# Experts: the normalised input of the routing made by ScalarE instead of VectorE

## What was changed

In the routing of the experts VectorE no longer computes (X - mean) * rstd with four instructions of 128x128. It computes nmr = -mean * rstd once for the four tiles (128x4), and ScalarE makes each tile as rstd * X + nmr. ScalarE's new step stands at the same slot 2. The other layer norms are as they were.

```diff
+        nmr = sb("nmr", [128, GROUP])
...
+                self.nmr_ready = sem(f"{layer}_nmr_ready")
...  ScalarE, route(g)
+                def xh(_):
+
+                    act.wait_ge(M.nmr_ready, g + 1)
+                    for s in range(GROUP):
+                        xs = X[:, g * GROUP + s, :]
+                        nc.scalar.activation(XHS[0][:, s, :], xs, ACT.Identity, bias=nmr[:, s:s + 1], scale=rstd[:, s:s + 1])\
+                            .then_inc(M.xh_ready, 1)
+
-                return dict(xt=xt, hi=hi, exp=exp, rw_turn=rw_turn)
+                return dict(xh=xh, xt=xt, hi=hi, exp=exp, rw_turn=rw_turn)
...  VectorE, route(g)
+                def xh(_):
+
+                    dve.wait_ge(M.rstd_ready, g + 1)
+                    V_.scalar_tensor_tensor(nmr[:], mean[:], -1.0, rstd[:], ALU.mult, ALU.mult).then_inc(M.nmr_ready, 1)
+
-                return dict(stats=lambda _: token_stats(M, g), var=lambda _: token_var(M, g), xh=lambda _: token_norm(M, g),
+                return dict(stats=lambda _: token_stats(M, g), var=lambda _: token_var(M, g), xh=xh,
```

## The program it belongs to

```python
xh = (x - mean(x)) / sqrt(var(x) + 1e-5)
logits = normalize(xh) @ normalize(sim_matrix) - sigmoid(gates)
rw = softmax(where(mask > 0, relu(logits), -inf))       # the two best if none is above 0
q, k, v = (sum_e rw[e] * (xh @ w[e]) for w in (q_proj, k_proj, v_proj))
attn = softmax(causal(q @ k.T / 8)) @ v
x = x + sum_e (attn * rw[e]) @ o_proj[e]
```

## Where the time went without the edit

| what | value |
|---|---|
| median of three runs | 580.22 us |
| the profiled execution, its own time | 579.68 us |
| its span in the trace | 577.9 us |
| whole span, busy: TensorE / VectorE / ScalarE / GpSimd | 78% / 72% / 56% / 25% |
| 450 to 465 us, busy of 15 us: TensorE / VectorE / ScalarE / GpSimd | 13.39 / 13.36 / 10.86 / 10.51 |
| 465 to 480 us, the same | 12.95 / 13.65 / 4.67 / 4.69 |
| the four normalising instructions of group 0, at 384.48 us, in the attention block | 1.11 us |
| granted TensorE clock in these two stretches | 1.00 |

### Profiler output for the unedited kernel

One profiled execution on the slowest core, in us unless ns is written; L12 is line 12 of the kernel. 1 busy time (PEld: TensorE's weight loads), 2 busy tenths in 40 slices (PEclk: granted clock), 3 DMA queues, 4 the chain that ended last, 5 costly groups with the idle time before them and its releaser, 6 DMA issues.

```text
span 577.9 us, 10382 instructions
## 1 busy us (share of the span) xinstructions
PE 449.4 (78%) x3466; PEld 351.7 (61%) x3466; DVE 414.3 (72%) x1134; ACT 323.2 (56%) x741; POOL 144.2 (25%) x135
## 2 busy tenths in 40 slices
PE   1579979898589693766885886798688888999696
PEld 1356657566357573544654564565577777787686
DVE  7467857587857888758758847777478898884644
ACT  1567959689352224745954955785444726628320
POOL 5000100001520123122033032110262643533600
PEclk9879989899597997688987977899877999999889
DMA  7502111112000000010111110110000000000001
GB/s 201 180 20 55 39 37 39 32 46 50 6 14 2 1 19 19 19 37 18 39 34 22 33 23 9 27 38 20 0 2 0 1 2 19 1 2 18 2 0 37
DMA packets 24522, 16.80 MB, mean 29 GB/s; under 512 B 4128, under 2 KB 22176, under 8 KB 24352
## 3 DMA queue, kind: packets, MB, share of 16 engines
q1 hardware_dynamic: 24480, 16.26, 11.3%
HBM read 6.82 MB, written 1.05 MB: 14 GB/s over the span
## 4 chain that ended last, share of the span: by engine, by line
PE 45%; DVE 29%; ACT 14%; issue 9%; POOL 2%; ACTq 0%; DVEq 0%; POOLq 0%
PE bank L697 6%; PE bank L899 4%; PE bank L741 3%; PE bank L712 3%; PE bank L726 3%; PE bank L750 3%; PE bank L724 3%; DVE XH L1184 2%; PE bank L685 2%; ACT P L1011 2%; PE bank L684 2%; PE bank L843 2%; ACT KT L999 2%; PE bank L845 2%; DVE TH L1599 2%
## 5 line engine op out<-in xcount | busy, mean ns | idle before, releaser
L1303 DVE TENSOR_REDUCE negm<-bank 128x4 bf16<-128x512 f32 x128 | 87.3, 687 | 19.3 <-PE bank L712 17.5
L1011 ACT ACTIVATE P<-bank 128x512 f32<-128x512 f32 x128 | 77.2, 604 | 24.7 <-PE bank L726 23.6
L712 PE MATMUL bank<-KD,QT 128*128 128x512 f32 x128 | 69.2, 547 | 13.7 <-DVE negm L1303 8.3
L697 PE MATMUL bank<-ident,QK 128*128 128x128 f32 x256 | 42.7, 322 | 38.6 <-DVE QK L1195 23.3
L726 PE MATMUL bank<-QD,KT 128*128 128x512 f32 x128 | 65.0, 508 | 0.0
L697 PEld LDWEIGHTS bank<-ident,QK 128*128 128x128 f32 x256 | 34.9, 166 | 47.1 <-DVE QK L1195 27.0
L724 PE MATMUL bank<-MT,sel 128*128 128x128 bf16 x512 | 54.5, 232 | 0.0
L843 PE MATMUL bank<-wqkv_hi,QK 128*128 128x384 f32 x128 | 49.4, 386 | 2.9 <-DVE wide L1481 2.5
L557 POOL TENSOR_TENSOR rstd<-vpe,mhalf 128x4 f32<-128x4 f32 x16 | 16.2, 1012 | 139.1 <-DVE vpe L1178 139.1
L845 PE MATMUL bank<-wqkv_hi,QK 128*128 128x384 f32 x128 | 46.3, 362 | 0.0
L844 PE MATMUL bank<-wqkv_lo,QK 128*128 128x384 f32 x128 | 46.0, 360 | 0.0
(11 more groups left out here) (198 smaller groups left out, 1055.8 us busy)
## 6 DMA issues: line engine op xcount, KB each, us to landing
QD<-QT SPq DMA_DIRECT2D x128, 64.0 KB, 2.1
CT<-ctx_dram SPq DMA_DIRECT2D x8, 256.0 KB, 3.3
wide<-wqkv_dram SPq DMA_DIRECT2D x1, 1536.0 KB, 6.6
X<-x_dram SPq DMA_DIRECT2D x4, 256.0 KB, 5.4
out_dram<-X SPq DMA_DIRECT2D x4, 256.0 KB, 2.0
wmo<-wmo_dram SPq DMA_DIRECT2D x1, 512.0 KB, 6.9
wkv<-wkv_dram SPq DMA_DIRECT2D x2, 128.0 KB, 3.5
HT<-wg_dram SPq DMA_DIRECT2D x1, 192.0 KB, 5.6
```

Source lines behind the costliest of these rows:

```text
L697: i = nc.tensor.transpose(bank[SIDE[w]][:, t * S:(t + 1) * S], QK4[:, s, w, 4 * t:4 * t + 4].rearrange("p h a d -> p (h a d)"), ident[:])
L712: nc.tensor.matmul(bank[S_BANK[n % 2]][:], QT[:, s, t, :], KD[:, s % 2, t].rearrange("p j k -> p (j k)"), start=True, stop=True).then_inc( ...
L1011: nc.scalar.activation(P[:, n % PRING, :], bank[ST_BANK[n % 2]][:], ACT.Exp, scale=SCORE_SCALE)\
L1303: V_.tensor_reduce(negm[:, s, 4 * t:4 * t + 4], bank[S_BANK[n % 2]][:].rearrange("p (j k) -> p j k", j=4), AX, ALU.max, negate=True).then_ ...
```

## On the chip

Run time went up by 1.1%.

| what | before | after |
|---|---|---|
| median of 20 runs each | 578.46 us | 584.83 us |
| lowest and highest | 572.51 to 580.79 us | 579.60 to 586.10 us |
| the profiled execution, its own time and its span | 579.68, 577.9 us | 584.02, 582.2 us |

The ratio of after to before is 1.0106, with a 95% interval of 1.0086 to 1.0126. The change makes the kernel slower by 1.06%, about 6.1 us. The profiled pair of executions differs by 4.3 us. (The 580.22 us stated ahead of the prediction was the median of the first three of these runs.) A run over 1.5% above the fastest of its kernel counts as slow and is left out of a ratio. A ratio is also not exactly the quotient of the two medians, which is 1.0110 here.

What follows compares the result with a forecast made beforehand. The prediction took VectorE and TensorE, both nearly full in the expert stage, as the bound, whichever is released later. It added 1.3 us for each of two groups and zero elsewhere: 580.2 + 2.6 = 582.8 us, range 579.3 to 585.0 us.

Steps and rivals of the forecast that it cites:

- The time forecast, 582.8 us as 580.2 + 2.6: Whole kernel: 580.2 us before plus 2.6 us added; chance 0.57 of slower by over 0.3%, 0.26 of within 0.3%.
- VectorE and TensorE are both nearly full, so the engine released later decides: Expert stage: whichever of these two engines is released later matters; 448 to 456 us taken as the pattern.
- The four steps on ScalarE, put at 1.3 us: ScalarE, ahead of weighting and exponentials: four new instructions start near 450.9 us and take about 1.3 us.
- The chain up to the transposes: Routing at 448 to 456 us: exponentials begin near 452.95 us, transposes near 454.65; TensorE through near 455.97, 1.5 us later.
- 1.3 us for each of the two groups: Two routings overlapping an attention output: delay left after GpSimd's later addition holds other VectorE work, 2.6 us in all.
- The routing of group 1 counted as zero: Routing without softmax: VectorE is free earlier, but GpSimd's addition and the second power come later; zero.
- The routing of group 0 counted as zero: First routing, inside the attention: trades 1.1 us of VectorE for 1.3 us of ScalarE; zero.
- The rival, that the removed hold bounds the stage, so that two thirds of 2.3 us come through in each of three groups: Expert stage: ScalarE absorbs the delay, about 575.6 us; faster by over 0.3% was given 0.17.

## Looking back

### Why the prediction was right in its direction and too small

**Main cause.** The change makes the kernel 1.06% slower (1.0086 to 1.0126) because ScalarE's new step stands ahead of the softmax exponentials in that engine's fixed order. ScalarE waits for `nmr`, which VectorE makes only behind the masked maximum, then works 1.65 us on the normalised input and 0.7 us on a weighting, and only then starts the exponentials. TensorE idles 3.12 us ahead of the softmax transposes where it idled 0.87 us. With the same step placed behind the exponentials, and the same work on ScalarE, the kernel took 577.5 us against 578.7 before (ratio 0.9993, 0.9956 to 1.0030). A stage here runs from the last addition into q, k and v of one group to that of the next (the first from the end of the attention block); the two stages in which a routing overlaps an attention output, the second and the third, took 38.1 and 38.0 us before, 39.2 and 40.8 with the change, and 38.4 each with the step behind the exponentials.

**The time forecast, 582.8 us as 580.2 + 2.6: inside its range, in part by luck.** The measured 584.8 us lies between the 579.3 and 585.0 that were given, but the base of 580.2 us, a median of three runs, was 1.8 us above the median of twenty. The added time was put at 2.6 us and is 6.1 to 6.4. In the traced pair the four stages together did add 2.65 us, but because two errors cancelled: a gain of 1.0 us counted as zero, and a loss of 1.6 us by the clock that the sum did not have.

**VectorE and TensorE are both nearly full, so the engine released later decides: right.** VectorE's normalising went from 3.43 us, held by GpSimd's addition, to 0.15 us. It then waited 2.75 us for the exponentials, so nothing of the saving came through where an attention output is overlapped.

**The four steps on ScalarE, put at 1.3 us: too small, 1.65 us.** I took the step from the exponential of the same tile, which has one operand with a value per row (the bias), as one instruction after another at 0.3 us. ScalarE's new instructions have two such operands, and four took 1.65 us, 0.41 us each. The Trainium skill, page "ScalarE: Activation LUTs", section "What ACT_TABLE_LOAD costs", states for a 128-row tile of N columns with fixed scale and bias 186 ns and 0.833 ns a column, 93 ns more for each operand with one value per row, and an overlap of 93 ns between neighbours. By that page four with scale and bias per row, on 128 columns, would take 4 x (186 + 2 x 93 + 107 - 93) + 93 = 1637 ns, an estimate; the trace agrees with 1.65 us.

**The chain up to the transposes: right.** Said: exponentials 2.25 us behind the masked maximum, softmax transposes 3.95 us, both sets of transposes done 5.27 us. Measured: 2.27, 3.96 and 5.05 us; before 0.03, 1.73 and 3.73. The longer step was made up by two things: it began 0.11 us behind the masked maximum where 0.2 was said, and the weighting and the exponentials each began 0.1 us before the work ahead of them ended, where they were added up in full.

**1.3 us for each of the two groups: right for the delay, and one term was left out.** With 14 transposes that nobody reads put into TensorE's idle time, both stages were 1.1 to 1.2 us longer than before in the trace and the clock stayed at 1.00. But in the kernel as changed the granted clock fell to 0.50 behind the idle time in the routing of group 3, in both traces taken of it, and that stage was 2.8 us longer. This missing term, 1.6 us in a stage, is the step that failed. The sum itself let TensorE idle for 3 us, and the kernel before has a place where the clock is down after idle time, 543 to 551 us (the stretch, its length, busy time and count of TensorE, its weight loads, VectorE, ScalarE and GpSimd, then the granted clock, the DMA share and GB/s):

```profile
543.00:547.00 4.00, 0.01 (x1) 0.00 (x0) 3.86 (x6) 0.00 (x0) 1.91 (x2) 0.85 0.00 0
547.00:551.00 4.00, 3.66 (x15) 3.50 (x16) 1.48 (x3) 0.00 (x0) 0.00 (x0) 0.50 0.02 4
```

**The routing of group 1 counted as zero: wrong, it gained 1.0 us.** The first stage, in which it stands, overlaps no softmax. VectorE's hold of 3.40 us is gone and the first operation on the logits comes 1.2 us sooner after the attention block's last addition (12.98 us for 14.15 us), although the addition of GpSimd starts later. With ScalarE's step in the first two routings alone, this stage took 36.03 us, as with the whole change (36.04 in both traces), against 37.07 before, all at a mean clock of 0.77.

**The routing of group 0 counted as zero: not contradicted.** The attention block ended 0.35 us later than before in the first trace of the change and 1.99 us later in the second, but it ended 5.86 us earlier in a kernel that was unchanged up to there, so a small effect cannot be read from it. With ScalarE's step in the first two routings alone the ratio was 1.0015 (0.9981 to 1.0049).

**The rival, that the removed hold bounds the stage, so that two thirds of 2.3 us come through in each of three groups:** it holds in the one stage without an attention output, with 1.0 us, and in neither of the two others.

The traced pair differs by +0.35 us up to the end of the attention block, by -1.03, +1.09, +2.81 and -0.22 us in the four stages, and by +1.30 us in the tail, together 4.3 us. The second trace of the change has the same terms to 0.05 us but the first, +1.99 us, and is 5.9 us longer than before. The medians differ by 6.4 us. A run in which the clock falls in both stages would be some 1.6 us longer than the traced ones; that is an estimate, and such a run of the change as made was not traced. The tail's 1.3 us lie behind everything the change touches and are not explained. So of the 6.4 us the four stages of the trace explain 2.65, and the rest stays open in part. That most of the loss goes with the place of the step is shown by the times with the step behind the exponentials: at most 0.3% is left there of the 1.06%.

### What to carry to other kernels

Work moved to an engine with idle time is free only at the place where that idle time lies: look at what the receiving engine does next in its order, and for whom. Here the same four instructions cost 1% ahead of the exponentials; behind them they cost 0.3 us in a stage and nothing that the timed runs show. When a sum lets TensorE wait some microseconds more than before, ask as a term of its own whether its clock will stay up, and if the wait can't be removed, some useless matmuls in it may pay (they made a stage 1.6 us shorter here; the timed ratios, 1.0057 and 1.0106, are too near each other for a proof). When a program's early part varies from run to run by as much as the effect, compare the lengths of the stages in the traces, with their clocks beside them.

### What the runs showed of the hardware

- Taking the held instructions off VectorE did not end the hold; another instruction was held instead. With the step behind the exponentials, a 128x4 multiply of two tiles in SBUF took 2.13 us, until GpSimd's addition of 2.64 us ended, where it otherwise takes 0.15 us. The weighting beside it, with one input in PSUM and one tile in SBUF, ran 0.74 us for two under the same addition, as without it. The Trainium skill, page "SBUF — State Buffer", section "Who interferes with whom", says that a VectorE instruction with two SBUF inputs contends with a GpSimd instruction that reads SBUF, and one with a single SBUF input outside the two-port modes does not; these two rows agree.
- The same idle time of 3.12 us on TensorE was followed by half the clock in one of two stages in both traces of the change as made, and in both stages with ScalarE's step in the last two routings alone. So the length of the idle time alone doesn't decide. With 1.69 us of useless transposes and 1.60 us of idle time in its place the clock fell in neither stage of the one trace.
- Fourteen transposes of 128x128 that nobody reads took 1.69 us at the full clock. The third stage with them was 1.6 us shorter than without; the second, in which the clock had not fallen, was as long as without (39.27 and 39.23 us).
